# Who subtracts out the low parts of the expert weights: GpSimd or VectorE

## What was changed

GpSimd's `split_lo` becomes an instruction of VectorE. VectorE does it in the step after the one in which ScalarE makes the high part, after its low part of the activations (`take_lo`) and before its product (`multiply`). The low parts of chunks 0 and 1 stand at fixed places ahead of the steps. In layer 0 GpSimd keeps the addition of residuals, two small splits and the clearing of buffers, now behind waits on the low parts 6 to 12; in layer 1 it has nothing left.

```diff
-    def splits_at(self, act, i):
+    def split_with(self, i):
+
         p, h = self.steps[i]
         if h == A and p + 2 < self.n_slots:
-            self.split_hi(act, p + 2)
-        elif h == A and self.n_slots <= p + 1 < len(self.order):
-            self.split_hi(act, p + 1)
-
-    def split_lo(self, pool, p):
-        self.w_hi.wait(pool, p + 1)
-        self.c.nc.gpsimd.tensor_tensor(self.w(p, 1), self.memory.raw[p % 2][:], f32(self.w(p, 0)),
+            return [p + 2]
+        if h == A and self.n_slots <= p + 1 < len(self.order):
+            return [p + 1]
+        return []
+
+    def split_lo(self, dve, p):
+        self.w_hi.wait(dve, p + 1)
+        self.c.nc.vector.tensor_tensor(self.w(p, 1), self.memory.raw[p % 2][:], f32(self.w(p, 0)),
                                        ALU.subtract).then_inc(self.w_lo.sem, 1)
...
-        self.splits_at(act, i)
+        for p in self.split_with(i):
+            self.split_hi(act, p)
 
     def on_vector(self, dve, i):
         for j in self.tails[i - 1] if i else ():
             self.take_lo(dve, j)
+        for p in self.split_with(i - 1) if i else ():
+            self.split_lo(dve, p)
         self.multiply(dve, i)
...
             def _(pool):
-                for p in range(L0_CHUNKS):
-                    moe.split_lo(pool, p)
+                for p in range(6, 13):
+                    moe.w_lo.wait(pool, p + 1)
                     if 6 <= p < 10:
...
                 route.split_gate_lo(dve)
+                moe.split_lo(dve, 0)
                 to.lo(dve, 0, A, moe.acc[A], gain=NC)
+                moe.split_lo(dve, 1)
                 mean_squares(B_)
...
-            @block.gpsimd
-            def _(pool):
-                for p in range(L1_CHUNKS):
-                    moe.split_lo(pool, p)
-
...
                 route.clear(dve, step)
+                moe.split_lo(dve, 0)
                 add_projected(A)
...
                 to.lo(dve, 4, A, moe.acc[A])
+                moe.split_lo(dve, 1)
                 to.ask_root(dve, step, B_)
```

## The program it belongs to

```python
# layer 0: 16 routed experts of 176 rows, top 4, and 2 shared experts (352 rows)
gu = jnp.einsum('th,eih->tei', x2, w1)
g, u = (gu[..., :I], gu[..., I:])
act = jax.nn.silu(g) * u
down = jnp.einsum('tei,ehi->teh', act, w2)
routed = jnp.einsum('te,teh->th', wfull, down)
...
# layer 1: 32 experts of 96 rows, top 8, cut at a cumulated share of 0.8
gu = x @ w_gu.T
g, u = jnp.split(gu, 2, axis=-1)
h = jax.nn.silu(g) * u
return (acc + h @ w_d.T * ce[:, None], None)
```

## The kernel as it stood

| what | value |
|---|---|
| median of three runs | 1206.83 us (1206.43 to 1207.28) |
| the profiled execution: its own time, its span | 1201.99 us, 1200.2 us |
| busy over the span: TensorE, VectorE, ScalarE, GpSimd | 87%, 64%, 51%, 29% |
| low parts on GpSimd (L1333), all 49 | median 1.85 us each |
| layer 0's expert steps, TensorE | about 495 to 738 us |
| layer 1's expert steps, TensorE | about 968 to 1190 us |
| TensorE busy from 1020 to 1180 us | 160.00 of 160 us |
| TensorE busy from 520 to 720 us | 192.87 of 200 us |
| VectorE's idle time before the products L1382 of layer 0, until TensorE / ScalarE | 44.7 us over 28 / 25.9 us over 12 |

### One profiled run, no edit

The page is one execution under the profiler, slowest core; times in us unless marked ns, Lnnn a source line. Parts: engine busy times, 40 slices in busy tenths (PEclk is TensorE's granted clock), DMA queues, the critical chain, the costliest instruction groups (busy, mean ns, idle before and its releaser), DMA issues. The chain is left out here.

```text
span 1200.2 us, 17337 instructions
## 1 busy us (share of the span) xinstructions
PE 1041.0 (87%) x5988; PEld 822.3 (69%) x5988; DVE 773.9 (64%) x1322; ACT 606.4 (51%) x1214; POOL 347.9 (29%) x501
## 2 busy tenths in 40 slices
PE   3999459999999998789999997687777696999997
PEld 1787338888888887567777775354444465888886
DVE  4699955665666665655665457789888575544454
ACT  4222046555655554733345444589898653333332
POOL 0122124222433232232312211276675242021200
PEclk9999769999999999989999999799999898999999
DMA  4000010011100100332333210389999723433321
GB/s 125 14 10 1 1 64 2 35 36 35 35 0 35 35 9 1 100 110 76 94 112 102 93 62 1 68 179 184 194 185 183 161 79 108 125 102 114 105 62 57
DMA packets 163107, 92.83 MB, mean 77 GB/s; under 512 B 140000, under 2 KB 141664, under 8 KB 162784
## 3 DMA queue, kind: packets, MB, share of 16 engines
q1 hardware_dynamic: 163040, 91.97, 29.6%
HBM read 57.07 MB, written 1.31 MB: 49 GB/s over the span
## 5 line engine op out<-in xcount | busy, mean ns | idle before, releaser
L2264 DVE TENSOR_REDUCE qa_top<-qa_s 128x1 f32<-128x1024 f32 x128 | 152.3, 1220 | 21.2 <-PE qa_s L2200 20.5
L2289 ACT ACTIVATE qa_e<-qa_s,qa_shift,kv_sq 128x1024 int16<-128x1024 f32 x128 | 153.0, 1202 | 22.2 <-POOL qa_shift L2171 21.1
L1333 POOL TENSOR_TENSOR moe_slot<-moe_raw,moe_slot 128x768 fp32r<-128x768 f32 x41 | 76.2, 1860 | 246.9 <-ACT moe_slot L1322 246.9
L2200 PE MATMUL qa_s<-kv_k_parts,hid 128*128 128x512 bf16 x256 | 79.1, 393 | 29.9 <-ACT qa_e L2289 23.4
L856 PE MATMUL ca_proj<-fT,ca_w 128*128 128x512 f32 x384 | 99.6, 407 | 3.2 <-DVE ca_w L966 3.2
L1363 PE MATMUL rb_moe_acc<-rb_moe_a,moe_slot 128*128 128x512 f32 x300 | 80.3, 405 | 11.5 <-DVE rb_moe_a L1409 11.3
L770 POOL TENSOR_TENSOR ca_e<-ca_e,ca_inv 128x128 f32<-128x128 f32 x64 | 25.6, 400 | 204.4 <-DVE ca_inv L1021 204.3
L1382 DVE TENSOR_TENSOR tb_moe_m<-tb_moe_ps_u,tb_moe_gated 128x512 f32<-128x512 f32 x48 | 33.2, 692 | 79.5 <-PE tb_moe_ps_u L1344 69.1
L856 PEld LDWEIGHTS ca_proj<-fT,ca_w 128*128 128x128 f32 x384 | 70.7, 192 | 18.2 <-DVE ca_w L966 3.6
L1382 DVE TENSOR_TENSOR rb_moe_m<-rb_moe_ps_u,rb_moe_gated 128x512 f32<-128x512 f32 x50 | 34.6, 691 | 72.3 <-PE rb_moe_ps_u L1344 44.7
L1344 PE MATMUL rb_moe_ps_g<-fT,moe_slot 128*128 128x512 f32 x300 | 80.7, 405 | 0.0
(11 more groups left out here) (359 smaller groups left out, 2384.4 us busy)
## 6 DMA issues: line engine op xcount, KB each, us to landing
moe_raw<-in_rb_moe_w SPq DMA_DIRECT2D x25, 384.0 KB, 3.7
moe_raw<-in_tb_moe_w SPq DMA_DIRECT2D x24, 384.0 KB, 3.3
ca_raw<-in_ca_w SPq DMA_DIRECT2D x8, 768.0 KB, 4.2
tb_moe_rows<-tb_moe_routes SPq DMA_DIRECT2D x32, 192.0 KB, 2.8
rb_moe_rows<-rb_moe_routes SPq DMA_DIRECT2D x40, 128.0 KB, 2.9
tb_moe_rows<-tb_moe_routes SPq DMA_DIRECT2D x32, 128.0 KB, 2.9
ca_raw_o<-in_ca_wo SPq DMA_DIRECT2D x8, 256.0 KB, 2.6
tb_moe_rows<-tb_moe_routes SPq DMA_DIRECT2D x32, 64.0 KB, 2.7
```

The costliest lines, as they stand in the source:

```text
L1333: self.c.nc.gpsimd.tensor_tensor(self.w(p, 1), self.memory.raw[p % 2][:], f32(self.w(p, 0)), ALU.subtract).then_inc(self.w_lo.sem, 1)
L2200: ins = nc.tensor.matmul(ps_s[i % 3][:, half * HALF:(half + 1) * HALF], a.q_now[t % 2][:, h, :], a.k_parts[:, h // 2, half * HALF:(half + ...
L2264: nc.vector.tensor_reduce(top[:, i % 4:i % 4 + 1], ps_s[i % 3][:], AX.X, ALU.max, negate=True).then_inc(top_done, 1)
L2289: nc.scalar.activation(e[i % n_e][:], ps_s[i % 3][:], ACT.Exp, bias=shift[:, i % 4:i % 4 + 1], scale=a.sq[:, t, h:h + 1], accum_out=total[ ...
```

## Expected

TensorE was taken to set the pace in the long middle of both expert layers, so only their starts could gain: 1.3 us in layer 0 and 2.5 in layer 1, 1206.8 - 3.8 = 1203.0 us, range 1198.5 to 1208.5.

## On the chip

New time over old: 0.9942, so faster.

| | median of all runs | range |
|---|---|---|
| before | 1206.43 us (5 runs) | 1203.83 to 1207.28 |
| after | 1199.10 us (5 runs) | 1197.22 to 1199.88 |

The ratio is 0.9942, with a 95% interval of 0.9928 to 0.9955: the kernel is faster by 7.3 us, 0.6%. The profiled execution of after took 1197.22 us (span 1195.5 us), that of before 1201.99 us (span 1200.2 us), so the two traces differ by only 4.8 us; what the traces attribute is this smaller difference.

A forecast was written before the change was run, and what follows sets the result against it.

The forecast's parts named there:

- The reading of the stretches: Routing in both expert layers: small VectorE operations, 1.70 and 1.77 us beside GpSimd's subtraction, are locked out; expected to go.
- Layer 0's term: Start of layer 0: two stretches, about 2.7 us, go; added low parts take half back; gain about 1.3 us.
- Layer 1's term: Start of layer 1: routing weights reach the DMA earlier; 1.3 + 0.8 and about 0.4 behind it, gain 2.5 us.
- the long wait: Layer 1: 8.44 us wait for a chunk's raw weights stays, starts earlier, ends with low part of 1.0, not 1.8.
- The step that failed: Start of each layer, where every step brings a chunk: the change adds about 1 us to VectorE per step.
- Nothing to pay in the long middle: Middle of both expert layers: TensorE sets the pace, low parts of 1.0 us fit VectorE's idle time; nothing counted.
- The strongest way to slower: First steps of both layers: gates and products wait for low parts behind the routing; about 1213 us, slower chance 0.15.

## Looking back

### Why the prediction was right on the direction and short on the size

- **The main cause of the measured gain**: in layer 0's first steps VectorE computes the routing, and two of its operations, with two inputs in SBUF each, are no longer held while GpSimd reads SBUF: they took 1.49 and 1.70 us and take 0.26 and 0.22. With layer 0 alone changed the kernel took 1198.43 us, 0.9945 of the time before; the whole change gave 0.9942. By the traces layer 0's expert layer is 5.82 us shorter, 4.97 of them by its second down product. When GpSimd was made to read SBUF again at the old moments, with the low parts left on VectorE, an operation of the routing went from 0.26 back to 1.35 us and the second down product came 1.9 us later; when it only wrote for as long, both stayed as they were. Of the four runs in which GpSimd was given work again, the two with reads (0.9984 and 0.9985 of before) lie clear of the interval of the change, and the two with writes (0.9964 and 0.9960) overlap it. The Trainium skill, "SBUF — State Buffer", section "Who interferes with whom", says that a VectorE instruction with two SBUF inputs contends with a GpSimd instruction that reads SBUF and not with one that only writes it; these runs agree.
- **The reading of the stretches was right.** The forecast took the stretches of 1.5 to 1.8 us in the routing for a lock-out by GpSimd. That the low part is made in 0.95 instead of 1.85 us is not the reason in layer 0: in the trace of the kernel before TensorE had no idle time ahead of that layer's gate products, and with a GpSimd subtraction added after each of the 25 low parts layer 0 lost 3.7 us although the low parts stayed fast. None of these runs brought back the whole loss of the kernel before: only one of the two stretches ahead of the first down product returned, and the low clock did not.
- **Layer 0's term, 1.3 us, was mis-sized: it measured 5.8.** The forecast counted 2.7 us for the two stretches ahead of the first down product and took half off for the added low parts. Nothing had to be taken off: to the first down product the traces show 2.75 us gained. The one low part added ahead of the routing fell into 0.81 us in which VectorE had been idle, and the next stands behind the operation that TensorE waits for. The forecast also left out what the wait did afterwards: before, TensorE stood 3.65 us, the granted clock fell to 0.50, and six matmuls took 2.93 and then 2.44 us; after, 1.67 and 1.67. From the first down product to the second it was 7.07 us before and 4.85 after, 2.2 us more gained. The 2.93 us stood beside the wait in the row that the forecast used, and it priced slow matmuls in layer 1 alone. This share of the clock is read from the one trace of the kernel before. Another 0.8 us came in the middle (a wait of 1.16 us at a down product is 0.37), where the forecast counted nothing.
- **Layer 1's term, 2.5 us, was not there: it measured zero** (240.70 us before, 240.79 after; 239.44 with GpSimd's low parts beside the new layer 0). The forecast had the routing weights stored 1.3 us earlier and the long wait behind them shorter by the faster low part; from the transposition L1181 on, the first of the layer, both came true. The store of the routing weights comes 1.3 us earlier, counted from the transposition L1181 (30.88 instead of 32.15 us), and the gate product behind the long wait 2.6 us earlier, with a wait of 7.02 instead of 8.44 us. The step that failed is that added low parts cost VectorE only their own 1 us. The first one was put ahead of the additions of the projection; VectorE works in order, and stood idle 4.59 us until the chunk had landed and its high part was made. L1181 came 2.4 us later for it, counted from the layer's first product. With that low part moved behind the additions, TensorE's wait there fell from 3.55 to 0.87 us and 1.6 of the 2.4 us were gone; the other 0.9 us are about the low part's own 0.96 us.
- **Nothing to pay in the long middle: right.** The forecast counted nothing for the steps in which TensorE sets the pace. In layer 1 TensorE's matmuls of after follow those of before at the same distance (0.08 us) all through the steady steps, with 28 us more busy time on VectorE over the kernel.
- **The strongest way to slower**, gates and products that wait for low parts on VectorE, did happen in small: in the changed kernel TensorE waits 0.86 us for a low part in layer 0 and 0.76 us in layer 1, beside the long wait there. It costs far less than the stretches gave back.
- **The sum**: 3.8 us forecast, 7.3 us measured, 4.8 us between the two traces. Of the 7.3 us, 5.8 are attributed. The remaining 1.5 us stay open: the second attention, which the change doesn't touch, takes 216.36 us in the one trace of before, whose execution was 4.4 us under its median, and 217.72 to 222.15 us in the seven others, so that a single trace of before cannot settle a difference of this size. The time of 1199.1 us lies near the lower end of the forecast range, and that it lies inside is in part luck: the term of layer 0 was 4.5 us too small and that of layer 1 2.5 us too large, and had layer 1 brought its 2.5 us as well, the time would have been about 1196.6 us (an estimate, 1199.1 less 2.5), below the range.

### What to carry to other kernels

- An engine with idle time is not free help: look for operations of VectorE with two SBUF inputs that run several times their usual duration beside a GpSimd instruction that reads SBUF (1.70 instead of 0.22 us here). In a stage in which VectorE sets the pace, giving VectorE that work itself can be faster than leaving it to GpSimd.
- When work moves to another in-order engine, check not only its duration but what it waits for, and what stands behind it in the list. Here one position in the list cost 1.6 of the 2.6 us that layer 1 gained in its routing.
- Price a wait of TensorE with the matmuls behind it: a wait of 3.65 us cost a further 2.2 us at the lower clock. For waits of 2 to 2.5 us the traces show both levels behind them, so such a price is a chance and not a certainty.

### What the runs showed of the hardware that was not expected

- GpSimd's memsets of 128x1024 float32, 0.95 us each and two in a row, held no operation of VectorE with two SBUF inputs (0.26 and 0.68 us, as alone), while a subtraction of about the same length held each that started during it until it was done.
- A held operation of VectorE ended sooner after the read than its own length: the 128x96 operation 0.11 us after it (508.99 and 508.88 us; alone it takes 0.26), the 128x512 ones 0.55 us (alone 0.68), the 128x768 one 0.82 us (alone 0.95).
- Some operations with one input were held as well, all of them tensor_scalars: a 128x128 one took 1.32 us while GpSimd ran one of its own subtractions, in the run with 50 memsets, and 0.22 us in the changed kernel; the 1.77 us in the kernel before was a tensor_scalar too. These were held by writes also: a 128x2048 one took 2.09 us beside a memset of GpSimd of 1.80 us, and 0.69 in the changed kernel, where it started just after that memset. The product of a PSUM bank and an SBUF buffer was not held by any GpSimd work.
- Two waits of TensorE close together, 2.18 and 1.99 us, were followed by the lower clock (0.72 over 6 us, matmuls at 2.42 and 2.45 us for six), while 2.21 and 1.42 us in the changed kernel were not (1.00 from 526 to 532 us). A single wait of 1.23 us with another of 0.45 behind it was not either: the six matmuls took 1.66 us. But the length of such a wait does not decide by itself: a wait of 2.06 us in layer 1, in the same code, was followed by six matmuls in 2.93 us in the kernel before and in 1.67 us in the run with only layer 0 changed. At one down product of layer 0 the eight traces have waits of 2.18 to 2.54 us, followed by six matmuls in 2.52 and 2.57 us in two of them, 1.98 us in a third and 1.65 to 1.67 us in the five others.
